# Mamba-style layer with two feed-forward layers: later wait for two stores, another reciprocal, three reorderings

## What was changed

The step phase no longer waits for its stores; their readers in the next phase wait (`kept`). For that, what is being stored lies in tensors that live on: `par` in a part of `cv`, `dat` in `dab`, and ScalarE waits before it first writes that part of `cv`. VectorE's reciprocal of u = 1 + e becomes an exponential of -ln(u) on ScalarE. In the prologue two gates move between the projections, and the third ahead of the first turn. In slot 0 VectorE does `add_out` ahead of `low_output`. Wait counts are renumbered to match (left out).

```diff
         self.eye8 = sb("eye8", [P, HPG, P])
+        self.cv = sb("cv", [P, 2, XBC, SEQ])
+        self.dab = sb("dab", [P, 2, HPG * P])
+        self.kept = S("m_kept")
...
-        par = sb("par", [P, GROUPS, NT, 4, HPG])
+        par = ahead.cv[:].rearrange("p b j t -> p (b j t)")[:, 4 * SEQ:].rearrange("p (g a k h) -> p g a k h", g=GROUPS, a=NT, k=4)
...
-        dat = sb("dat", [HEADS, NT, P])
+        dat = ahead.dab[0:HEADS].rearrange("h r (a t) -> h (r a) t", t=P)
...
             for g in range(GROUPS):
-                sp.dma_start(dat_dram[g].rearrange("a (h t) -> h a t", h=HPG), dat[g * HPG:(g + 1) * HPG, :, :]).then_inc(out, 16)
-            sp.wait_ge(v, 13)
-            sp.wait_ge(ac, 10)
+                sp.dma_start(dat_dram[g].rearrange("a (h t) -> h a t", h=HPG), dat[g * HPG:(g + 1) * HPG, :, :]).then_inc(ahead.kept, 16)
+            sp.wait_ge(v, 12)
+            sp.wait_ge(ac, 11)
             sp.dma_start(par_dram.rearrange("g p a k h -> p g (a k h)"),
-                         par[:].rearrange("p g a k h -> p g (a k h)")).then_inc(out, 16)
-            sp.wait_ge(out, 16 * (GROUPS + 1))
+                         par.rearrange("p g a k h -> p g (a k h)")).then_inc(ahead.kept, 16)
...
-            dve.reciprocal(t1[:], u[:]).then_inc(v, 1)
+            dve.wait_ge(v, 5)
+            dve.wait_ge(ac, 4)
+            dve.tensor_tensor(t2[:], t2[:], t1[:], ALU.mult).then_inc(v, 1)
             dve.wait_ge(v, 6)
-            dve.tensor_tensor(t2[:], t2[:], t1[:], ALU.mult).then_inc(v, 1)
...
             act.activation(an[:], al[:], ACT.Exp).then_inc(ac, 1)
+            act.wait_ge(ac, 2)
+            act.activation(t1[:], dt[:], ACT.Exp, scale=-1.0).then_inc(ac, 1)
...
                     piece(None, i, wg_dram[0, :, i - XBC, :])
+                sp.wait_ge(ahead.kept, 16 * (GROUPS + 1))
                 load_dab(0, 0, 0)
...
+                if kind != "first":
+
+                    dve.wait_ge(sacc_zero, 1 if hf == 0 or s == 0 and kind == "head" else 1 + ((s - 1) % SLOTS + 1))
+                    add_out(u - 1, (s - 1) % SLOTS)
                 if s == 0:
                     low_output(it, (0, 1))
-                if kind != "first":
-
-                    dve.wait_ge(sacc_zero, 1 if hf == 0 or s == 0 and kind == "head" else 1 + ((s - 1) % SLOTS + 1))
-                    add_out(u - 1, (s - 1) % SLOTS)
...
                 for j in range(XBC):
+                    if j == 4:
+                        act.wait_ge(ahead.kept, 16 * (GROUPS + 1))
                     evac(0, j, 0, yi_done, 1)
                     if XBC + j < WP:
                         high_piece(None, XBC + j)
+                    if j >= 4:
+                        silu_gate(j - 4, j - 4)
                 silu_conv(0, 0)
-                silu_gate(0, 0)
+                silu_gate(2, 2)
                 tokens(0, 0, 0, 0)
-                for w in range(1, GATES_AHEAD):
-                    silu_gate(w, w)
...
                     conv_in(0, 0, j, 0, max(3 * (j - 1), 0))
-                gate(0, 0, 0)
+                    if j >= 4:
+                        gate(j - 4, 0, j - 4)
+                gate(2, 0, 2)
                 pe.wait_ge(eye_ld, 16)
                 turn_in(0, 0, 0, 0)
-                for w in range(1, GATES_AHEAD):
-                    gate(w, 0, w)
```

More of the change, by code:

```diff
@@ L293, in step_phase @@
         al, an = sb("al", [P, HEADS]), sb("an", [P, HEADS])
-        par = sb("par", [P, GROUPS, NT, 4, HPG])
+        par = ahead.cv[:].rearrange("p b j t -> p (b j t)")[:, 4 * SEQ:].rearrange("p (g a k h) -> p g a k h", g=GROUPS, a=NT, k=4)
         masks = sb("masks", [P, 4, P])
-        dat = sb("dat", [HEADS, NT, P])
+        dat = ahead.dab[0:HEADS].rearrange("h r (a t) -> h (r a) t", t=P)
         pc = [ctx.enter_context(nc.psum_tensor(f"st_pc{i}", [P, 512], F32)) for i in range(6)]
         pt = [ctx.enter_context(nc.psum_tensor(f"st_pt{i}", [P, 512], F32)) for i in range(2)]
-        ld, v, ac, mm, tr, dtc, out = (S("st_" + n) for n in ("ld", "v", "ac", "mm", "tr", "dtc", "out"))
+        ld, v, ac, mm, tr, dtc = (S("st_" + n) for n in ("ld", "v", "ac", "mm", "tr", "dtc"))
         block = ctx.enter_context(nc.Block())
@@ L326, in _ @@
             for g in range(GROUPS):
-                sp.dma_start(dat_dram[g].rearrange("a (h t) -> h a t", h=HPG), dat[g * HPG:(g + 1) * HPG, :, :]).then_inc(out, 16)
-            sp.wait_ge(v, 13)
-            sp.wait_ge(ac, 10)
+                sp.dma_start(dat_dram[g].rearrange("a (h t) -> h a t", h=HPG), dat[g * HPG:(g + 1) * HPG, :, :]).then_inc(ahead.kept, 16)
+            sp.wait_ge(v, 12)
+            sp.wait_ge(ac, 11)
             sp.dma_start(par_dram.rearrange("g p a k h -> p g (a k h)"),
-                         par[:].rearrange("p g a k h -> p g (a k h)")).then_inc(out, 16)
-            sp.wait_ge(out, 16 * (GROUPS + 1))
+                         par.rearrange("p g a k h -> p g (a k h)")).then_inc(ahead.kept, 16)
         @block.gpsimd
         def _(pool):
-            pool.wait_ge(v, 11)
+            pool.wait_ge(v, 10)
             for j in range(XBC):
@@ L353, in _ @@
             dve.tensor_tensor(t2[:], e[:], t2[:], ALU.subtract).then_inc(v, 1)
-            dve.reciprocal(t1[:], u[:]).then_inc(v, 1)
+            dve.wait_ge(v, 5)
+            dve.wait_ge(ac, 4)
+            dve.tensor_tensor(t2[:], t2[:], t1[:], ALU.mult).then_inc(v, 1)
             dve.wait_ge(v, 6)
-            dve.tensor_tensor(t2[:], t2[:], t1[:], ALU.mult).then_inc(v, 1)
+            dve.tensor_tensor(t2[:], t2[:], dt[:], ALU.add).then_inc(v, 1)
             dve.wait_ge(v, 7)
-            dve.wait_ge(ac, 2)
-            dve.tensor_tensor(t2[:], t2[:], dt[:], ALU.add).then_inc(v, 1)
-            dve.wait_ge(v, 8)
             dve.scalar_tensor_tensor(out=dt[:], in0=z, scalar=0.0, in1=t2[:], op0=ALU.max, op1=ALU.add).then_inc(v, 1)
@@ L363, in _ @@
             dve.tensor_scalar(al[:], an[:], -1.0, None, ALU.mult).then_inc(v, 1)
-            dve.wait_ge(v, 10)
+            dve.wait_ge(v, 9)
             dve.tensor_tensor(a[:].rearrange("p (a h) -> p a h", a=NT), dt[:].rearrange("p (a h) -> p a h", a=NT),
@@ L373, in _ @@
             dve.memset(dat[:, :, 0:1], 0.0).then_inc(dtc, 1)
-            dve.wait_ge(ac, 6)
+            dve.wait_ge(ac, 7)
             dve.tensor_tensor(par_of(WDT_), by_head(t1), by_head(dt), ALU.mult).then_inc(v, 1)
@@ L387, in _ @@
                 act.activation(ahead.wx[:, 0, j, :], ahead.sacc[:, j, :], ACT.Copy).then_inc(ahead.w_hi, 1)
-            act.wait_ge(v, 11)
+            act.wait_ge(v, 10)
             act.activation(e[:], a[:], ACT.Exp).then_inc(ac, 1)
@@ L401, in _ @@
             pe.wait_ge(ld, 32)
-            pe.wait_ge(v, 11)
+            pe.wait_ge(v, 10)
             for i, m in ((0, 2), (2, 1), (4, 3)):
@@ L405, in _ @@
                     pe.matmul(pc[i + h][:], masks[:, m, :], a[:, h * 512:(h + 1) * 512], start=True, stop=True).then_inc(mm, 1)
-            pe.wait_ge(ac, 4)
+            pe.wait_ge(ac, 5)
             for j in range(4):
@@ L440, in sem @@
             return S("m_" + n)
-        xn, wx, sacc, cp, eye8 = ahead.xn, ahead.wx, ahead.sacc, ahead.cp, ahead.eye8
+        xn, wx, sacc, cp, eye8, cv, dab = ahead.xn, ahead.wx, ahead.sacc, ahead.cp, ahead.eye8, ahead.cv, ahead.dab
         eye_ld, cp_ld, xn_ld, first_ld, w_hi, w_lo = ahead.eye_ld, ahead.cp_ld, ahead.xn_ld, ahead.first_ld, ahead.w_hi, ahead.w_lo
@@ L448, in ssm_phase @@
         dpar = sb("dpar", [P, 2, HPG])
-        cv = sb("cv", [P, 2, XBC, SEQ])
         sg = sb("sg", [P, 4, 512])
-        dab = sb("dab", [P, 2, HPG * P])
         dec = sb("dec", [P, 2, HPG * P])
@@ L872, in slot @@
                     x_and_m(u + 1, q + (c == 3), it + (s + 1) // SLOTS, (s + 1) % SLOTS)
-                if s == 0:
-                    low_output(it, (0, 1))
                 if kind != "first":
@@ L878, in slot @@
                     add_out(u - 1, (s - 1) % SLOTS)
+                if s == 0:
+                    low_output(it, (0, 1))
                 for what, j in end:
```

## What the kernel has to compute

```python
dt_p = jax.nn.softplus(dt + dt_bias)
A = -jnp.exp(A_log)
dA = jnp.exp(dt_p * A)
dtx = dt_p[..., None] * x
def step(state, inp):
    dA_t, dtx_t, B_t, C_t = inp
    state = state * dA_t[..., None, None] + dtx_t[..., None] * B_t[:, :, None, :]
    y_t = jnp.einsum('bhpn,bhn->bhp', state, C_t)
    return (state, y_t)
...
y = jnp.moveaxis(ys, 0, 1) + x * D[None, None, :, None]
...
yn = yn * jax.nn.silu(gate)
out = jnp.einsum('bli,di->bld', yn, out_proj_w)
```

## Baseline

| what | value |
|---|---|
| time, median of 3 runs (lowest, highest) | 2739.41 us (2736.06, 2740.0) |
| profiled execution's time, and its span | 2735.82 us, 2734.0 us |
| mean granted TensorE clock | 0.972 |
| busy: TensorE products, weight loads | 2559.0 us (94%), 2049.1 us (75%) |
| busy: VectorE, ScalarE, GpSimd | 2003.2 us (73%), 1420.1 us (52%), 1537.2 us (56%) |
| the first slot's first product starts at | 146.38 us |

### Profiler output for the unedited kernel

The page is one execution under the profiler, slowest core; times in us unless marked ns, Lnnn a source line. Parts: engine busy times, 40 slices in busy tenths (PEclk is TensorE's granted clock), DMA queues, the critical chain, the costliest instruction groups (busy, mean ns, idle before and its releaser), DMA issues. The chain is left out here.

```text
span 2734.0 us, 42210 instructions
## 1 busy us (share of the span) xinstructions
PE 2559.0 (94%) x12392; PEld 2049.1 (75%) x12392; DVE 2003.2 (73%) x2639; ACT 1420.1 (52%) x2379; POOL 1537.2 (56%) x1279
## 2 busy tenths in 40 slices
PE   6499999999999999999999999999959999989997
PEld 5377777787777777777777777777747888777775
DVE  5588898888988888898988988888833344444423
ACT  2366666676666666666666666666532222221221
POOL 1168778787777868778787877878640000240000
PEclk9899999999999999999999999999979999999999
DMA  5522222222222234322222222222224312432211
GB/s 188 172 91 73 88 79 71 79 79 74 79 88 70 78 112 127 102 73 79 79 64 86 72 93 74 71 79 79 65 75 131 123 58 75 125 98 95 77 33 55
DMA packets 164769, 239.81 MB, mean 88 GB/s; under 512 B 26944, under 2 KB 87488, under 8 KB 164560
## 3 DMA queue, kind: packets, MB, share of 16 engines
q1 hardware_dynamic: 162976, 233.22, 27.2%
q0 software_dynamic: 1712, 5.56, 0.7%
HBM read 196.92 MB, written 41.81 MB: 87 GB/s over the span
## 5 line engine op out<-in xcount | busy, mean ns | idle before, releaser
L691 POOL TENSOR_TENSOR m_q_acc<-m_q_acc,m_q_mask 128x576 f32<-128x576 f32 x448 | 644.1, 1438 | 122.9 <-ACT m_q_mask L950 87.7
L60 PE MATMUL m_p_in<-m_xn,m_wx 128*128 128x512 f32 x2304 | 576.7, 402 | 17.9 <-issue 16.7
L60 PEld LDWEIGHTS m_p_in<-m_xn,m_wx 128*128 128x128 f32 x2304 | 441.0, 194 | 114.5 <-issue 17.4
L743 DVE SCALAR_TENSOR_TENSOR m_cv<-m_p_in,m_cp,m_cv 128x511 f32<-128x511 f32 (+2 forms) x576 | 427.4, 745 | 121.0 <-ACT m_cv L912 107.4
L60 PE MATMUL m_p_ou<-m_ow,m_yt 128*128 128x512 f32 x1536 | 393.4, 405 | 6.8 <-DVE m_yt L774 6.8
L60 PE MATMUL m_p_gate<-m_wg,m_xn 128*128 128x512 f32 x1536 | 377.8, 395 | 0.7 <-ACT m_sg L924 0.7
L945 ACT ACTIVATE m_q_mask<-m_q_w 128x576 f32<-128x576 f32 x448 | 303.3, 677 | 120.7 <-DVE m_q_w L802 98.3
L60 PEld LDWEIGHTS m_p_ou<-m_ow,m_yt 128*128 128x128 f32 x1536 | 282.8, 191 | 66.5 <-issue 7.3
L60 PEld LDWEIGHTS m_p_gate<-m_wg,m_xn 128*128 128x128 f32 x1536 | 283.6, 188 | 59.3 <-ACT m_sg L924 1.1
L1109 PEld LDWEIGHTS m_p_yi<-m_dtx,m_dec 128*128 128x128 f32 x2048 | 247.7, 193 | 99.1 <-issue 57.6
L950 ACT ACTIVATE m_q_mask<-m_q_mask 128x576 f32<-128x576 f32 x448 | 307.4, 686 | 14.2
(11 more groups left out here) (193 smaller groups left out, 3847.7 us busy)
## 6 DMA issues: line engine op xcount, KB each, us to landing
m_dab<-dat SPq DMA_DIRECT2D x128, 512.0 KB, 3.7
m_raw<-in_wx_dram SPq DMA_DIRECT2D x90, 256.0 KB, 2.7
m_raw<-in_ow_dram SPq DMA_DIRECT2D x64, 256.5 KB, 3.9
t_xn<-xnt SPq DMA_DIRECT2D x32, 512.0 KB, 6.5
m_raw<-in_wg_dram SPq DMA_DIRECT2D x62, 256.0 KB, 3.0
m_q_w<-in_w_dram SPq DMA_DIRECT2D x32, 288.0 KB, 3.5
dq<-m_q_res SPq DMA_DIRECT2D x32, 288.0 KB, 2.3
xnt<-n_xh SPq DMA_DIRECT2D x16, 512.0 KB, 2.9
```

What stands on the lines that cost most here:

```text
L60: last = pe.matmul(out, stat(a, k), mov(b, k), start=(n == 0), stop=(n == 3 * kt - 1))
L691: pool.tensor_tensor(q_acc[:], q_acc[:], q_mask[:, j % 2, :, :], ALU.subtract).then_inc(q_add, 1)
L743: dve.scalar_tensor_tensor(out=cv[:, b, j, d:SEQ], in0=p_in[j % 2][:, 0:SEQ - d], scalar=cp[:, b, j, 3 - d:4 - d], in1=cv[:, b, j, d:SEQ], ...
```

## Measured

The kernel now needs 0.92% less time.

The changed kernel takes 2712.28 us (median of 4 runs, 2708.13 to 2714.37) against 2737.73 us for the kernel before, measured beside it: a ratio of 0.9908, 95% interval 0.9892 to 0.9924, or 25.5 us less. The profiled execution, the fastest of the four, has a span of 2706.3 us against 2734.0, so the traces differ by a little more, 27.7 us. Executions of one kernel also differ in the clock that they were granted: of eight more of the kernel before, seven took 2736.33 to 2740.03 us at a mean granted clock of 0.970 to 0.973, and one 2723.78 us at 0.977.

The account below looks back on a forecast made before the run. The prediction took the step phase and prologue as serial and TensorE as nearly always busy in the loop. About 11 us from the start plus 11 of 14.7 us in slot 0 make 22 us, so 2717 us, range 2708 to 2728.

Parts of the forecast that it names:

- Late wait for the stores: Step phase's end: of 8.4 us from par's store to the next phase's first load, 6.5 to 7 come off; barrier stays.
- Exponential for the reciprocal: Step phase: ScalarE's exponential, about 1.1 us, replaces VectorE's reciprocal; the product starts near 77.2, which takes off 4 us.
- The gates' new places: Prologue: fills the 3.35 us stall before the first turn but lays open the chain behind it; counted zero.
- `add_out` ahead of the low parts: Slot 0 of every group: order alone removes TensorE's 14.7 us of waits in 15 groups; 11 us kept.
- TensorE then has no other wait that would take the gain back at once: Slot 1, behind the removed wait: the reason for keeping 11 of 14.7 us, with some perhaps lost later on dense VectorE.
- The feared way to a slower kernel: Loop: low parts 0.7 us later delay two weight loads, yt late 16 times; stores hold prologue; about 2750 us; slower 0.02.

## Afterwards

### Why the prediction was right, and where its reason was not

Forecast were 2717 us, 2708 to 2728; measured 2712.28, down from 2737.73.

- Late wait for the stores, forecast 6.5 to 7 us: right, 7.3 us. The gap from the end of the store's issue to the next phase's first load went from 8.43 to 1.09 us, and no engine on the path waited for the stores: ScalarE wrote over par at 119.06 us, as soon as the projection that it empties had ended (118.98 us).
- Exponential for the reciprocal, forecast 4 us: right, 4.2 us. The step to the decay product starts 4.5 us earlier, of which 0.3 were there when the step phase began.
- The gates' new places, forecast zero: nearly so, 0.6 us. From the first projection to the first slot's products it was 33.8 us and is 33.2: a stall of 3.35 us before the first turn became one of 2.59 us before these products.
- Together 12.2 us in the traces for a forecast of 11, all kept: with the start changed alone the kernel was 13.5 us faster (ratio 0.9949, 0.9933 to 0.9966) and its loop as long as before.
- `add_out` ahead of the low parts, forecast 11 us: TensorE waited 14.7 us for `add_out` to free its bank p_ou, and the forecast took the wait to be worth its own length, less a little lost later. The size came out, 12.4 us in the traces and 10.2 us with this order alone (0.9954, 0.9938 to 0.9971), and the wait is gone. The step that failed is "TensorE then has no other wait that would take the gain back at once". It has one in the same slot: the turn (a transposition on TensorE) for the next slot, ahead of which VectorE must have made the low part of yt, the turned yn. TensorE's waits there rose from 4.6 to 27.1 us over the loop, and its idle time went from 67.5 to 73.6 us. The forecast also gave no price to the clock behind the wait. That 11 and 12.4 lie so close is luck: the clock, which was left out, and the new wait, which was denied, nearly cancel.

The main cause of the measured outcome is twofold. In the start 12.2 us of serial time are gone. In the loop TensorE comes sooner to the turn in slot 1 of each group: it used to get there late, because it ran at half clock behind its waits, and 12.4 us are won. Before, two short waits in slot 1 (1.3 us for VectorE's decays, 1.0 us for `add_out`) were followed by a stretch at half clock in all 15 groups that have the second; in one of them products of 1.08, 0.60 and 3.00 us took 2.07, 1.06 and 3.37. From the slot's first main product to the turn it took 12.07 us in the mean. With the second wait gone it is 10.88 us, and VectorE sets it. Fifteen times the difference is 17.9 us; in three groups the clock now falls behind the turn's wait, at 1.5 us each. That leaves an estimate of 13.4 us, near the 12.4. Over the loop time at half clock fell from 99.0 to 51.2 us, TensorE's busy time by 18.5 us (granted clock 0.97 to 0.99), against 6.1 us more idle time.

What shows that the clock made the turn late is a run that left the order and the length of the wait as they were and only gave TensorE four products to do in it, about 1.2 us a group: 2711.17 us, a loop 25.0 us shorter, the turn after 10.05 us in the same group. The clock need not stay up for the change's own gain, though. In 6 of the 15 groups it still fell behind the first wait alone; there the missing second wait was enough, and those groups are no longer than the others: one followed another after 116.66 to 116.70 us, where the clock stayed up after 116.59 to 116.74. Either remedy brings TensorE to the turn about as early as VectorE allows, so the two gains do not add up.

With the new order added to the four products the kernel took 2719.59 us, 8.4 us more: the order by itself costs time, since VectorE's chain gets longer. Its low part of yt starts 0.84 us later, and the pair of low parts takes 0.83 us more, 3.38 for 2.55. The pair ran beside two of GpSimd's instructions with two inputs (TENSOR_TENSOR) then, and took 1.41 us in the first group, where it fell between them. In one group after the change only the first of the two was such an instruction, and then GpSimd cleared buffers (MEMSET):

```profile
1085.36 1.99 PE L1113 MATMUL m_p_yi<-m_dtx,m_dec 128*128 128x64 f32 x16 [1.30 <-DVE m_dec L770]
...
1085.65 1.40 POOL L693 TENSOR_TENSOR m_q_acc<-m_q_acc,m_q_mask 128x576 f32<-128x576 f32 x1 [1.04 <-ACT m_q_mask L952]
1085.75 2.51 DVE L818 SCALAR_TENSOR_TENSOR m_ow<-m_raw,m_ow 128x512 fp32r<-128x512 f32 x2
...
1086.99 1.45 POOL L730 MEMSET m_sacc<- 128x512 f32 x3
...
1095.38 0.63 PE L1057 MATMUL m_p_turn<-m_eye,m_cv 128*128 128x128 f32 x4 [1.19 <-issue]
```

There the pair took 2.51 us with the new order too, the turn came after 10.02 us, and TensorE waited 1.19 us for it instead of 2.07. No run took GpSimd's work away; that GpSimd is the reason is read from the timelines.

The mean granted clock of the whole execution, 0.972 before and 0.983 after, makes 153 and 92 us at half clock (twice the missing share, times 2734.0 and 2706.3 us). The Trainium skill, "TensorE: Matmul & The Clock Gate", section "Terms", puts the cost of such time at one half of it, by which the estimate is 30 us. TensorE's busy time fell by 21.6 us (2559.0 to 2537.4), so the trace agrees in kind. That it is less fits that TensorE also waits in those stretches: in the loop it was busy in 89.1 of the 99.0 us before and 49.8 of the 51.2 after, and half of that difference is 19.6 us, near the 18.5 measured. The same page, section "HAM oscillation — how this bites in real kernels", tells of a loop in which TensorE falls to half clock once a round behind its waits. There they are longer and for transfers; here the clock fell behind waits of 1.3 and 1.0 us for VectorE.

The feared way to a slower kernel was that the low parts, 0.7 us later, delay the next weights' loads, so that yt comes late in every group. yt did come 0.84 us later in the group told of above, but not by the loads. ScalarE's waits for them rose from 62.9 to 86.0 us; still, ScalarE had done its half of yt by 859.16 us there, and VectorE began its own at 861.10.

### What to carry to other kernels

A short wait of TensorE can cost more behind it than its own length: compare the durations of the products after a wait with the same products elsewhere, and the granted clock of that stretch, before pricing the wait. When a wait is removed, split the result into busy and idle time; where busy time falls with the same instructions, look at the granted clock. Then look for what sets the next wait, over all rounds of the loop and not in one. Work put into a wait that cannot be removed may pay, and a reorder that shortens the wait but lengthens the chain of the engine that sets the next one may pay little.

### What the runs showed of the hardware

- Behind two waits of 1.32 and 1.00 us, with 1.99 us of products between them, TensorE was granted half clock in a loop that is dense otherwise: 0.59 over the 4 us behind them in one group, 0.62 over 9 us and 0.67 over 5 us in two others, and at half clock for a while in all 15 groups. Behind a wait of 1.3 us alone it was so in 6 of 15 groups of the changed kernel (0.50 over 3 us in the first) and in 10 of 15 with `add_out` alone moved. What decides in which groups is open.
- Kernels with the same prologue differ by 4.2 us in it: with `add_out` alone moved 2.8 us of them were lost from the first turn on, which took 1.09 us and the gate behind it 5.11, at half clock, where the kernel before had 0.63 and 3.00.
- One pair of low parts on VectorE took 1.41, 2.55 or 3.38 us. The Trainium skill, "SBUF — State Buffer", section "SBUF: two separate sides", has a port pair that VectorE, with two inputs in SBUF, and a GpSimd instruction that reads SBUF can only hold one after the other. The timeline agrees: the longer the pair, the more of GpSimd's instructions ran beside it, and where GpSimd cleared a buffer beside the second piece the pair took 2.51 us instead of 3.38; no run here took GpSimd's work away.
